# Expert outputs scattered by choice and token instead of gathered by slot, with new instruction orders on ScalarE and TensorE in the last two layers

### What is the reference?

```python
def _L1_ffn_ref(x, rw1, rw2, w1, b1, w2, b2):      # mixture of experts
    probs = softmax(gelu(x @ rw1) @ rw2)
    wgt, idx = top_k(probs, 2)
    for e in range(8):
        Ye = gelu(x @ w1[e] + b1[e]) @ w2[e] + b2[e]
        Ce = gelu(b1[e]) @ w2[e] + b2[e]           # the output for a zero row
        for k in range(2):
            mask = idx[..., k] == e
            active = any(mask)
            out += active * wgt[..., k:k+1] * where(mask, Ye, Ce)
def _L2_ffn_ref(x, ...):                           # HID = 704
    return qlinear(silu(qlinear(x, gate)) * qlinear(x, up), down)
def _L3_ffn_ref(x, ...):                           # hidden 1024, bf16 rounding
    h = layernorm(x)                               # then blocks of 32 quantized to 8 bits
    h = mx_gelu(mx_linear(h, W1, b1))              # quantized again before W2
    return x + mx_linear(h, W2, b2)
x = x + L0(x); x = x + L1(x); x = x + L2(x); x = x + L3(x)
```

### What was edited?

Each expert tile's output is now scattered by an indirect DMA of GpSimd to a row of DRAM given by choice and token (`choice_rows`), five steps behind the gathers of inputs in the same loop. The row of each slot is worked out on VectorE (`rowo`). The zero-row outputs have eight rows of their own at the end. After the last tile, SyncE's queue loads `cb` and then `yr` with plain DMAs, one per choice and pair of tiles. The operations on the bias rows of layer 3 (`br`) are spread over the steps of the GpSimd loop before the last scatter. In layers 2 and 3 the loads of ScalarE's tables, the copy of u3, the odd tiles' Gelu, the combination of pair 1, the finishing of tiles (some in pairs) and some matmuls take new places; the last tile is quantized, transposed and copied in two halves. The diff, cut to its core:

```diff
@@ -157,7 +158,7 @@
         zeros = sb("zeros", [P, C])
         tri = sb("tri", [P, P])
         Y1 = nc.dram_tensor("token_rows", (1 + NT, C), F32, kind="Internal").ap()
-        YG = nc.dram_tensor("slot_outputs", (TILES * P, C), F32, kind="Internal").ap()
+        YT = nc.dram_tensor("choice_rows", (1 + 2 * NT + E, C), F32, kind="Internal").ap()
         lg = small[:, 128:192].rearrange("p (t e) -> p t e", t=T)
         pr = small[:, 192:256].rearrange("p (t e) -> p t e", t=T)
...
@@ -301,6 +302,16 @@
                 sp.dma_start(big[:, at + W2_AT:at + EW].rearrange("p (c n) -> p c n", c=IC),
                              A["moe_w2"][e].rearrange("(c p) n -> p c n", p=P)).then_inc(s["ld_w"], 16)
                 sp.wait_ge(s["ld_w"], 32 * (e + 1))
+
+            for b in range(2):
+                sp.wait_ge(yg_stored[b], 16 * (TILES // 2))
+            sp.dma_start(cb[0:E, :], YT[1 + 2 * NT:1 + 2 * NT + E, :]).then_inc(s["ld_cb"], 16)
+            sp.wait_ge(s["ratio_ready"], 4)
+            sp.wait_ge(s["ps1_ready"], 2 * TILES)
+            for p in range(G):
+                for k in range(2):
+                    at = 1 + k * NT + 2 * p * P
+                    sp.dma_start(yr[k][:, 2 * p:2 * p + 2], YT[at:at + 2 * P, :].rearrange("(t p) c -> p t c", p=P)).then_inc(ld_yr[p], 16)
 
...
-            for j in range(TILES):
-                if j >= 3:
-                    pool.wait_ge(s["xt_ready"], j - 2)
-                gp.indirect_dma_start(out=xg[:, j % 3], out_offset=None, in_=Y1,
-                                      in_offset=bass.IndirectOffsetOnAxis(ap=rowi[:, j:j + 1], axis=0)).then_inc(ld_xg[j % 3], 16)
-            for j in range(3):
-                pool.wait_ge(ld_xg[j], 16 * (TILES // 3))
...
-            for b in range(2):
-                pool.wait_ge(yg_stored[b], 16 * (TILES // 2))
-            pool.wait_ge(s["crow_ready"], 1)
-            pool.wait_ge(s["pos_ready"], 1)
-            pool.wait_ge(s["ratio_ready"], 4)
-            gp.indirect_dma_start(out=cb[0:E, :], out_offset=None, in_=YG,
-                                  in_offset=bass.IndirectOffsetOnAxis(ap=crow_i[0:E, :], axis=0)).then_inc(s["ld_cb"], 16)
-            for i in range(T):
-                for k in range(2):
-                    gp.indirect_dma_start(out=yr[k][:, i], out_offset=None, in_=YG,
-                                          in_offset=bass.IndirectOffsetOnAxis(ap=posi[:, k, i:i + 1], axis=0))\
-                      .then_inc(ld_yr[i], 16)
...
+            def bias_term(n):
+                if n == 0:
+                    link(gp.memset(pick[:], 0.0))
+                    for row in (0, 64, 96):
+                        link(gp.memset(pick[row:row + 1, :], 1.0))
+                    pool.wait_ge(s["ld_l3rows"], 16 * 5)
+                    link(gp.tensor_copy(br, brf))
+                elif n == 4:
+                    gp.tensor_copy(br[96:P], brf[96:P]).then_inc(s["br_ready"], 1)
+                    pool.wait_ge(s["br_ready"], 1)
+                elif n == 2:
+                    link(gp.tensor_copy(br[64:P], brf[64:P]))
+                else:
+                    part = slice(64, P) if n == 1 else slice(96, P)
+                    link(gp.tensor_tensor(brf[part], brf[part], br[part], ALU.subtract))
+
+            for j in range(TILES + 5):
+                if j < TILES:
+                    if j >= 3:
+                        pool.wait_ge(s["xt_ready"], j - 2)
+                    gp.indirect_dma_start(out=xg[:, j % 3], out_offset=None, in_=Y1,
+                                          in_offset=bass.IndirectOffsetOnAxis(ap=rowi[:, j:j + 1], axis=0)).then_inc(ld_xg[j % 3], 16)
+                if j == 5:
+                    pool.wait_ge(s["rowo_ready"], 1)
+                if j >= 6:
+                    pool.wait_ge(yg_stored[(j - 6) % 2], 16 * ((j - 6) // 2 + 1))
+                if j >= TILES:
+                    if j == TILES:
+                        for b in range(3):
+                            pool.wait_ge(ld_xg[b], 16 * (TILES // 3))
+                        bias_term(0)
+                    if j < TILES + 4:
+                        bias_term(j - TILES + 1)
+                if j >= 5:
+                    pool.wait_ge(s["yo_ready"], j - 4)
+                    gp.indirect_dma_start(out=YT, out_offset=bass.IndirectOffsetOnAxis(ap=rowo[:, j - 5:j - 4], axis=0),
+                                          in_=yo[:, (j - 5) % 2], in_offset=None).then_inc(yg_stored[(j - 5) % 2], 16)
...
                 sc.activation(yo[:, j % 2], ps[5 + 2 * (j % 2)][:, 0:C], ACT.Copy).then_inc(s["yo_ready"], 1)
-                act.wait_ge(s["yo_ready"], j + 1)
-                act.dma_start(YG[j * P:(j + 1) * P, :], yo[:, j % 2]).then_inc(yg_stored[j % 2], 16)
...
+            def copy_u3(i):
+                for h in range(2):
+                    act.wait_ge(s["u3_ready"], 2 * i + h + 1)
+                    if i >= 2:
+                        act.wait_ge(s["g3_ready"], i - 1)
+                    sc.activation(a3[i % 2][:, h * 512:(h + 1) * 512], ps[4 + h][:], ACT.Copy).then_inc(s["a3_ready"], 1)
+
             def gelu_l3(i):
-                for h in range(2):
-                    n = 2 * i + h
-                    act.wait_ge(s["u3_ready"], n + 1)
-                    ins = sc.activation(a3[i % 2][:, h * 512:(h + 1) * 512], ps[4 + h][:], ACT.Copy)
-                    ins.then_inc(s["a3_ready"], 1)
                 act.wait_ge(s["a3_ready"], 2 * i + 2)
                 if i >= 2:
...
+            def copy_last(h):
+                act.wait_ge(s["q3_tr"], T + h)
+                act.wait_ge(s["d3_ready"], T - 2)
+                sc.activation(q3T[(T - 1) % 2][:, 4 * h:4 * h + 4], last_bank[h][:].bitcast(BF16)[:, 0:4 * P].rearrange("p (c t) -> p c t", c=4),
+                              ACT.Copy).then_inc(s["q3T_ready"], 1)
+
             def copy_ob(i):
                 act.wait_ge(s["d3_ready"], i + 1)
                 if i >= 2:
                     act.wait_ge(s["x_done"], i - 1)
-                sc.activation(ob[i % 2], ps[7][:, 0:C], ACT.Copy).then_inc(s["ob_ready"], 1)
+                sc.activation(ob[(i + 1) % 2], ps[7][:, 0:C], ACT.Copy).then_inc(s["ob_ready"], 1)
 
...
@@ -717,6 +740,8 @@
                     sigmoid_l3(p - 1)
                 if p >= 1 and p + 1 < G:
                     sigmoid_l2(p + 1)
+                if 1 <= p < G:
+                    sc.preload_act_table(ACT.Silu)
                 if p >= 3:
                     copy_ob(2 * p - 5)
                 if p < G:
@@ -735,12 +760,23 @@
                     sigmoid_l2(1)
                     head_y2(1)
                 if 1 <= p <= G:
+                    sc.preload_act_table(ACT.Gelu_apprx_tanh)
+                if 2 <= p <= G:
+                    gelu_l3(2 * p - 3)
+                if 1 <= p <= G:
                     copy_hqT(p - 1)
-                    sc.preload_act_table(ACT.Gelu_apprx_tanh)
+                    copy_u3(2 * p - 2)
                     gelu_l3(2 * p - 2)
-                if p >= 2:
+                if 1 <= p < G:
+                    sc.preload_act_table(ACT.Sigmoid)
+                if p == G + 1:
+                    copy_last(0)
+                    copy_last(1)
+                elif p >= 2:
                     copy_q3T(2 * p - 3)
                 if 1 <= p <= G:
+                    copy_u3(2 * p - 1)
+                if p == G:
                     gelu_l3(2 * p - 1)
             copy_ob(T - 1)
...
@@ -1067,11 +1102,14 @@
             dve.wait_ge(s["rows_ps"], 1)
             link(ve.tensor_copy(rowf[:, 0], ps[6][:, TILES:2 * TILES]))
             link(ve.scalar_tensor_tensor(rowf[:, 1], ps[6][:, 0:TILES], float(P), rowf[:, 0], ALU.mult, ALU.add))
-            ve.tensor_copy(rowi[:], rowf[:, 1]).then_inc(s["rows_ready"], 1)
-
-            link(ve.tensor_tensor(crow[:], tbase, identf[:, 0:E], ALU.mult))
-            link(ve.tensor_reduce(crow_f[:], crow[:], AX.X, ALU.add))
-            ve.tensor_copy(crow_i[:], crow_f[:]).then_inc(s["crow_ready"], 1)
+            link(ve.tensor_scalar(rowf[:, 0], rowf[:, 1], NT + 0.5, -float(NT), ALU.is_gt, ALU.mult))
+            ve.tensor_tensor(rowi[:], rowf[:, 0], rowf[:, 1], ALU.add).then_inc(s["rows_ready"], 1)
+
+            ve.tensor_copy(row_c[:, 0, 0:1], onesf[:, 0:1])
+            ve.tensor_tensor(row_c[:, 0, 1:TILES], te_[:, 0, 1:TILES], te_[:, 0, 0:TILES - 1], ALU.subtract)
+            link(ve.tensor_scalar(row_c[:, 1], te_[:, 0], 1.0 + 2 * NT, identf[:, 0:1], ALU.add, ALU.mult))
+            link(ve.tensor_tensor(row_c[:, 2], row_c[:, 0], row_c[:, 1], ALU.mult))
+            ve.tensor_tensor(rowo[:], row_c[:, 2], rowf[:, 1], ALU.add).then_inc(s["rowo_ready"], 1)
 
             gate, coef = gc[:, :, 1], gc[:, :, 0]
...
                 dve.wait_ge(s["q3_ready"], i + 1)
 
+            def last_quant(h):
+                half = slice(4 * h, 4 * h + 4)
+                i = T - 1
+                t = m3[:, 0:512].bitcast(BF16)[:, 512 * h:512 * h + 512]
```

(102 more changed lines are left out.)

### What did one profiled run look like?

How to read it: one execution, slowest core, us unless ns; L and a number is a source line. 1 busy time by engine, 2 the same in 40 slices (tenths; PEclk the granted TensorE clock), 3 DMA queues, 4 the chain that set the end, 5 groups by cost and what they waited for, 6 DMA issues and landing times.

```text
span 471.2 us, 7317 instructions
## 1 busy us (share of the span) xinstructions
PE 389.1 (83%) x2604; PEld 339.0 (72%) x2614; DVE 343.8 (73%) x511; ACT 293.3 (62%) x517; POOL 76.9 (16%) x96
## 2 busy tenths in 40 slices
PE   3998672997852999999999999999977977878674
PEld 3998640776731789999999999999845865667432
DVE  5999989695667999999999149600330796777795
ACT  6996764689870677667676675674511448383753
POOL 3000102000110431112032011280175000000000
PEclk9999797898985699999999999999987899898897
DMA  7500000000178228210614956500033000000000
GB/s 288 183 1 1 2 0 0 1 0 1 42 238 311 83 74 312 75 44 27 222 35 135 303 211 173 196 13 24 22 91 89 0 1 1 13 1 24 4 20 33
DMA packets 23669, 38.82 MB, mean 82 GB/s; under 512 B 2233, under 2 KB 18250, under 8 KB 23506
## 3 DMA queue, kind: packets, MB, share of 16 engines
q1 hardware_dynamic: 15442, 23.39, 14.9%
q10 hardware_dynamic: 5920, 8.65, 5.4%
q0 software_dynamic: 2272, 6.30, 4.4%
HBM read 33.10 MB, written 5.24 MB: 81 GB/s over the span
## 4 chain that ended last, share of the span: by engine, by line
PE 59%; DVE 22%; ACT 9%; issue 6%; DMA 2%; POOL 2%; SPq 0%; DVEq 0%; ACTq 0%; POOLq 0%; another core or an unknown queue 0%
PE bank L1499 18%; PE bank L1478 18%; PE bank L1560 5%; PE bank L1338 3%; PE bank L1550 2%; PE bank L1309 2%; DVE scr L794 2%; DVE scr L796 2%; DVE big L1158 1%; PE bank L1470 1%; PE bank L1604 1%; PE bank L1356 1%; PE bank L1583 1%; DMA v<-in_kT 1%; ACT big L702 1%
## 5 line engine op out<-in xcount | busy, mean ns | idle before, releaser
L1478 PE MATMUL bank<-big,yT 128*128 x384 | 86.7, 379 | 0.0
L594 ACT ACTIVATE yT<-bank,big 128x128 f32<-128x128 f32 x192 | 54.7, 370 | 46.9 <-PE bank L1499 44.0
L1478 PEld LDWEIGHTS bank<-big,yT 128*128 128x128 f32 x384 | 71.2, 190 | 8.7
L373 POOL DMA_INDIRECT xg<-token_rows,rowi x24 | 31.3, 1302 | 139.3 <-PE bank L1470 116.1
L357 POOL TENSOR_TENSOR small<-small 128x2 f32<-128x2 f32 (+1 forms) x9 | 9.9, 1102 | 185.5 <-DVE small L1178 81.5
L1309 PE MATMUL bank<-identf,scr 128*128 128x128 f32 x240 | 32.6, 298 | 3.8 <-DVE scr L807 3.8
L1309 PEld LDWEIGHTS bank<-identf,scr 128*128 128x128 f32 x240 | 31.8, 215 | 4.1 <-DVE scr L807 4.0
L1550 PE MATMUL bank<-y2r,qgu 128*128 128x256 f32 x192 | 30.1, 319 | 4.9 <-DVE big L1158 2.3
L1550 PEld LDWEIGHTS bank<-y2r,qgu 128*128 128x128 f32 x192 | 28.0, 223 | 6.2 <-DVE big L1158 2.5
L1499 PEld LDWEIGHTS bank<-ygT,w3T 128*128 128x128 f32 x256 | 30.8, 198 | 1.0 <-issue 0.6
L1499 PEld LDWEIGHTS bank<-ygT,big 128*128 128x128 f32 x256 | 29.8, 192 | 2.0 <-issue 1.6
(11 more groups left out here) (342 smaller groups left out, 838.7 us busy)
## 6 DMA issues: line engine op xcount, KB each, us to landing
big<-in_moe_w SPq DMA_DIRECT2D x16, 1024.0 KB
slot_outputs<-yo ACTq DMA_DIRECT2D x24, 128.0 KB
v<-in_kT SPq DMA_DIRECT2D x2, 512.0 KB, 4.5
big<-in_gateT SPq DMA_DIRECT2D x1, 1024.0 KB, 7.0
big<-in_upT SPq DMA_DIRECT2D x1, 1024.0 KB, 9.1
big<-in_downT SPq DMA_DIRECT2D x1, 1024.0 KB, 11.6
x<-in_x_bsc SPq DMA_DIRECT2D x1, 1024.0 KB, 13.6
token_rows<-y POOLq DMA_DIRECT2D x4, 256.0 KB, 7.6
```

What stands on the lines that cost most here:

```text
L373: gp.indirect_dma_start(out=xg[:, j % 3], out_offset=None, in_=Y1, in_offset=bass.IndirectOffsetOnAxis(ap=rowi[:, j:j + 1], axis=0)).then_ ...
L594: ins = sc.activation(hT[j % 2][:, c], ps[1 + 2 * (j % 2) + c // 4][:, (c % 4) * P:(c % 4 + 1) * P], ACT.Gelu, bias=b1s[:, c, j:j + 1])
L1478: ins = te.matmul(ps[5 + 2 * (j % 2)][:, 0:C], hT[j % 2][:, c], big[:, bass.ds(at + (W2_AT + c * C), C)], start=(c == 0), stop=(c == IC - 1))
```

### How fast was the old version?

| | before |
|---|---|
| time, median of 3 runs | 473.29 us |
| profiled execution | 472.93 us, span 471.2 us |
| TensorE busy | 389.1 us (83%) |
| VectorE busy | 343.8 us (73%) |
| ScalarE busy | 293.3 us (62%) |
| GpSimd busy | 76.9 us (16%) |
| expert tiles, TensorE | to 336.74 us, about 7.03 us a tile |
| layers 2 and 3 | from 349.4 us to the end |
| load of one 512 KB half of kT, issue to landing | 4.5 us |

### What was predicted before the run?

TensorE was taken to set the expert stage's pace, with a serial tail behind its last tile. The terms summed as 473.3 - 6.5 - 4.5 - 1.5 + 0.2 = 461.0 us, range 455 to 467 us.

### What happened to the run time?

New time over old: 0.9601, so faster.

The changed kernel took 455.25 us (median of 4 runs, 454.35 to 456.46) against 474.02 us for the kernel before (4 runs): a ratio of 0.9601, with a 95% interval of 0.9561 to 0.9642, so 18.8 us less. The profiled execution took 456.11 us with a span of 454.3 us, 16.9 us less than the span before.

The account below looks back on a forecast made before the run.

Parts of the forecast that it names:

- Step 1: Behind the last expert tile: scatter lands at 340.1 us, first pair's load at 344.6 us, transposes start 2.5 us sooner.
- Step 2: Start of layer 2: TensorE, filled by bias products, keeps full clock, worth 3 to 5 us; with the shorter tail 6.5 us.
- Step 3: Pair boundaries in layers 2 and 3: hidden Sigmoid table load and moved odd Gelu save 1.5 us at each of three, 4.5 us.
- Step 4: Last tile: halving its quantization, transposes and 1.03 us copy saves about 1.5 us.
- The feared loss: Expert tiles: scatters in GpSimd's fixed order delay gathers or release of yo, 0.6 us in each of 24 tiles, 14.4 us, giving 475.4 us.
- The extra VectorE operation: Ahead of the gathers: one more VectorE operation costs 0.2 us.
- VectorE as the next limit: Last 20 us: VectorE's own nearly unbroken work could take over as the limit and make the gain smaller; no size given.

### Why the direction was right and the sum too small

The forecast was 461.0 us (455 to 467 us) from 473.3 us, 12.3 us less; measured were 18.8 us less (455.25 against 474.02 us). Every part was forecast with the right sign, but two terms were much too small, and the reasons given for both were wrong in part: TensorE did not keep its full clock, and hiding a table load brought nothing. That the time lies in the range, by 0.25 us, is luck in part, as the largest piece of the surplus is a wait that the forecast did not name.

**The main cause.** The largest part comes from doing away with GpSimd's indirect gathers behind the last expert tile: with the scatter and the plain loads put alone into the kernel before, layer 2 of the first pair of tiles was done 10.7 us sooner in the trace, and the kernel took 464.72 us against 472.74 us, 8.0 us of the 18.8 us by the measured times. Three things make up these 10.7 us. The transposes of the first pair start 2.3 us sooner. The 12 gathers for the later pairs no longer run under layer 2, worth 5.2 us: with these 12 left out of the kernel before, layer 2 of the first pair came 5.2 us sooner, though nothing waited for them at that time; and 16 gathers without any user, put back into the changed kernel, made that pair 5.2 us later and the ratio to the kernel before 0.9704 instead of 0.9601. The trace with the 16 gathers is of an execution of 462.74 us, while three of the six of that kernel took 459.4 to 459.5 us, and 1.0 us of its 5.2 us lies ahead of the transposes. The remaining 3.2 us go with the shorter half-clock stretch, 3.4 us for 10.2 us: 2.3 us lie between the transposes and the first Silu (6.1 us, against 8.4 us in the kernel with the 12 gathers left out) and 0.9 us behind it. No run changed the clock alone, so this share is read from the traces and not shown.

**Step 1, the tail is shortened by scatter and plain loads: right in kind, its parts off.** The scatter was sized at 2.69 us after a gather; its end was seen 3.2 us after its start, and it started 0.76 us after its data. The load of the first pair was sized at 4.5 us; its rows were in use 3.5 us after issue. The transposes were forecast 2.5 us sooner (near 346.8 us; the forecast's own terms, 337.2, 2.69, 4.5 and 2.1 us, add up to 346.5 us) and came 2.0 us sooner. The first pair was combined 10.4 us behind the experts, with and without the new order of the bias products; but in the changed kernel TensorE was still in those products, at half clock, and began the transposes at 10.8 us.

**Step 2, TensorE filled with bias products keeps its full clock, and tail and clock together give 6.5 us: this step failed.** TensorE was filled, and its clock fell all the same, from 2.4 to 1.2 GHz (granted 1.00 to 0.50) for 6.8 us. With the scatter and loads alone, in the old order of the bias products, the low stretch was only 3.4 us; with the bias products of all four pairs in a row it was again 6.8 us, and layer 2 of the first pair came 0.5 us later. The kernel as a whole took 462.43 us with that order and 464.72 us without it, but the intervals of the two ratios overlap, so whether the order helps the whole is open. Up to the fall TensorE had worked on the bias products, whose operands have 16 rows, and it went on without idle time. The Trainium skill ("TensorE: Matmul & The Clock Gate", the section "The HAM clock gate") names the same two levels and says that it is activity that releases the throttle; the two levels agree with the rows here, and this case adds that a TensorE that the profile shows as busy all the time can still lose the high clock. The 6.5 us were in truth 10.3 us, because the forecast read the late first Silu (24.4 us behind the experts) as nothing but slow matmuls. It was not: the Silu came 5.5 us after the first of its eight matmuls had started, and with the 12 gathers left out, at the same half clock, it came 2.3 us after. The next gate product and Silu stood on a wait whose releaser the profile calls remote. That wait stood in the trace of the kernel before, and the forecast left it out.

What the gathers hold is not settled. Each time it is work that waits for a bank of TensorE (the Silu and gate product of layer 2, the Sigmoid behind the transposes). The profile models the ends of matmuls, so it does not tell whether TensorE finished late or its signal was taken late. In the kernel before, the instruction queues fetched one packet between 330 and 372 us, at 344 us, and the late Silus and gate product fall between 357 and 365 us, so code loading does not explain them. In the kernel before and in the one with only the new layer orders the wait ended 3.9 and 3.7 us after the last gather had begun; in the kernel with gathers put back it ended 4.3 us before the last one was issued. The Trainium skill ("DMA: Bandwidth & Descriptors", the section "SWDGE vs HWDGE vs iDMA") states that for GpSimd's DMAs a core of GpSimd computes each descriptor and writes it to rings in SBUF, while those of SyncE and ScalarE are made in hardware. The trace agrees in what it can show: a gather of 128 rows occupies GpSimd for 0.95 us, every 1.25 us, while a plain load of 256 rows takes SyncE's queue 0.37 to 0.47 us (the last of the eight 1.52 us). Whether the rings have a part in the hold, no run here shows.

**Step 3, the new orders give 1.5 us at each of three boundaries, 4.5 us, by a hidden Sigmoid table load and by the odd tiles' Gelu, which no longer stands ahead of the Sigmoid: the size was too small and the first reason wrong.** The new orders alone, in the kernel before, gave 6.8 us between layer 2 of pair 0 and of pair 3 (58.1 for 64.9 us), almost all at two of the three boundaries (0.2, 2.0 and 4.5 us), and the kernel took 467.26 us against 472.74 us. Without the early table load the changed kernel took 455.62 us, within the noise of the 455.25 us with it. The load does hide 1.2 us at the boundary after pair 2, but TensorE then stands still for 2.0 us instead of 1.05 us ahead of the down products of pair 2 and runs them at half clock, 4.54 us for 2.86 us, which takes it back. The other orders together carry the gain. In the step to pair 3, the Sigmoid follows the addition of layer 2 by 2.3 us less (without the early load 1.4 us of this are gone), and from there the third Silu of the pair comes 2.0 us sooner, after gate and up product 1 was put ahead of the down product of layer 3. How the gain divides between the moved Gelu and this new place was read from the traces and not tried one by one. The Trainium skill ("ScalarE: Activation LUTs", "What ACT_TABLE_LOAD costs") gives 1,283 ns for the load and as much again and more for a drain, about 2.66 us a switch. The load agrees (1.28 us in every row); the drain does not show: leaving the early load out moved the boundary by 1.2 us.

**Step 4, the halves of the last tile give 1.5 us: the size agrees in the traces, the cause was not tried.** From layer 2 of the last pair to the end the changed kernel took 29.7 us; it was 31.3 us before and also 31.3 us with the new orders but without the halves. No run changed the halves alone, and the changed kernel has other clock-keeping matmuls there too.

**The feared loss did not come.** The expert tiles kept their pace of about 7.03 us with 24 scatters between the gathers; from the first expert matmul to the last the two traces do not differ (177.15 us). The extra VectorE operation ahead of the first gather was sized at 0.2 us, and from the end of layer 0 to the first expert matmul the two traces differ by 0.04 us. The forecast also feared VectorE as the next limit, as nearly unbroken in the last 20 us; in the kernel before it was busy 4.7 of each 5 us from 450 to 465 us, but only 1.6 of the last 6 us.

The sum as it stands: 10.3 us up to layer 2 of pair 0, 6.8 us in the three steps and 1.5 us at the end are 18.6 us between the two profiled executions, once the 1.7 us of layer 0, by which the changed kernel's trace is behind, are left aside. By whole kernels the scatter with plain loads gave 8.0 us and the orders of layers 2 and 3 gave 5.5 us, each alone; the 5.3 us left of the 18.8 us belong to the order of the bias products, the halves of the last tile and the noise, and no run parts them.

### What carries over to other kernels?

When an engine starts late on a bank that by the profile has long been written, ask what else runs at that time before putting it down to a slow clock; GpSimd's indirect DMAs are a suspect even if nobody waits for them. Where rows must be permuted, do it one tile at a time under the work that sets the pace, so that the serial end has only plain loads of whole blocks. And test a filler or a hidden load by itself: here the filler did not keep the clock and the early table load brought nothing that could be measured, while the new orders of the real work shortened the steps of layers 2 and 3 by 6.8 us.

### What did the runs show of the hardware that was not expected?

- Indirect gathers in flight held back work of ScalarE and VectorE that waits on TensorE: with 12 taken away it came 5.2 us sooner, with 16 unused ones added 5.2 us later (1.0 us of it ahead of the transposes).
- TensorE's clock fell to half while TensorE was busy without a gap: 6.8 us low with the 16-row bias products of all four pairs in a row and 3.4 us with half of them ahead of pair 0's transposes and half behind (there with 0.8 us of standing still between, 2.3 us ahead of the fall). Where it had stood still for 3.2 us ahead of those transposes it was 10.2 us.
- A pause of TensorE of 2.0 us instead of 1.05 us went with half clock in the down products behind it (4.54 us for 2.86 us), so about 1.3 us gained on ScalarE were lost on TensorE.
